# A Toeplitz convolution's DRAM copies, regrouped by pair of heads

## The diff under test

`shifts` was laid out [copy, head, 640 values], so the 16 copies of one head lay 80 KB apart and each copy of a batch was one run of 40 KB. It is now [pair of heads, copy, 1280 values]: the 16 copies of one head lie 5 KB apart, and the copying DMA reads and writes runs of 5 KB, 128 of them for a batch. The loads have the same count, sizes, slots and order; only their addresses in DRAM differ.

```diff
@@ copy_kernels, load_toeplitz @@
                 rows = kpad[bass.ds(n * BATCH, BATCH)]
-                src = bass.AP(tensor=rows.tensor, offset=rows.offset, ap=[[0, SPREAD], [KROW, BATCH], [1, KROW]])
-                sp.dma_start(shifts[:, bass.ds(n * BATCH, BATCH)], src).then_inc(s_kr, 16)
+                src = bass.AP(tensor=rows.tensor, offset=rows.offset,
+                              ap=[[2 * KROW, BATCH // 2], [0, SPREAD], [1, 2 * KROW]])
+                sp.dma_start(shifts[bass.ds(n * BATCH // 2, BATCH // 2)], src).then_inc(s_kr, 16)
...
-                    ap = shifts[0, h:h + 1, P:KROW]
+                    ap = shifts[q, 0, KROW * (h % 2) + P:KROW * (h % 2) + P + L]
                     src = bass.AP(tensor=ap.tensor, offset=ap.offset,
-                                  ap=[[H * KROW - FALL, SPREAD], [-1, FALL], [1, L]])
+                                  ap=[[2 * KROW - FALL, SPREAD], [-1, FALL], [1, L]])
...
-    shifts = nc.dram_tensor("shifts", (SPREAD, H, KROW), mybir.dt.float32, kind="Internal").ap()
+    shifts = nc.dram_tensor("shifts", (H // 2, SPREAD, 2 * KROW), mybir.dt.float32, kind="Internal").ap()
```

## What the kernel has to compute

```python
def _L1_cond_ref(u, log_dt, C, log_A_real, A_imag, D, length):
    K = _get_kernel(log_dt, C, log_A_real, A_imag, Lq)      # (32 heads, 512)
    n = 2 * Lq
    kf = jnp.fft.rfft(K, n=n)
    uf = jnp.fft.rfft(u, n=n)
    y = jnp.fft.irfft(uf * kf[None], n=n)[..., :Lq]         # causal convolution
    y = y + u * D[:, None]
    mask = (jnp.arange(Lq)[None, :] < length[:, None]).astype(u.dtype)
    return y * mask[:, None, :]
x = x + _L0_cond_ref(x, itok_B_0_7, L0_cond_W, L0_cond_Wr, L0_cond_A, L0_cond_B)
x = x + _L1_cond_ref(x, L1_cond_log_dt, L1_cond_C, L1_cond_log_A_real, L1_cond_A_imag, L1_cond_D, itok_B_78_3631)
```

## Where the time went without the edit

| | us |
|---|---|
| time, median of 2 (118.47 to 119.79) | 119.13 |
| the profiled execution | 118.08 |
| its span | 116.3 |
| PE busy in the span | 111.3 (96%) |
| DVE busy | 86.0 (74%) |
| load of `g` from `shifts`, 32 times 256 KB, median from issue to landing | 6.0 |
| copy `kpad` to `shifts`, 2 times 640 KB, median | 4.1 |

### One profiled run, no edit

How to read it: one execution, slowest core, us unless ns; L and a number is a source line. 1 busy time by engine, 2 the same in 40 slices (tenths; PEclk the granted TensorE clock), 3 DMA queues, 4 the chain that set the end, 5 groups by cost and what they waited for, 6 DMA issues and landing times.

```text
span 116.3 us, 2929 instructions
## 1 busy us (share of the span) xinstructions
PE 111.3 (96%) x1170; PEld 92.3 (79%) x1170; DVE 86.0 (74%) x213; ACT 41.7 (36%) x77; POOL 22.7 (19%) x59
## 2 busy tenths in 40 slices
PE   4999999999999979999999999999999999999991
PEld 4988788888888858888788888877888888888880
DVE  0076847798988899999799971534389989898852
ACT  5045803631851526994207239407201010101100
POOL 4115000200587895300003400003000000000000
PEclk9999999999999999999999999999999999999999
DMA  2898999000000000000006089999163999999954
GB/s 75 177 343 271 411 434 364 22 6 3 0 0 0 3 0 0 8 0 0 0 11 225 6 269 283 280 295 287 45 225 99 276 330 341 361 392 366 393 193 161
DMA packets 10702, 20.23 MB, mean 174 GB/s; under 512 B 2176, under 2 KB 2976, under 8 KB 10272
## 3 DMA queue, kind: packets, MB, share of 16 engines
q1 hardware_dynamic: 10544, 19.98, 52.7%
q10 hardware_dynamic: 144, 0.07, 0.2%
HBM read 15.76 MB, written 5.59 MB: 184 GB/s over the span
## 4 chain that ended last, share of the span: by engine, by line
PE 77%; DVE 17%; issue 2%; ACT 1%; POOL 1%; POOLq 0%; DVEq 0%
PE cv L803 11%; PE bank L753 6%; PE bank L755 6%; PE bank L756 6%; PE cv L805 6%; PE cv L847 4%; PE bank L740 3%; PE bank L743 3%; PE bank L746 3%; PE cv L814 3%; PE cv L811 3%; PE bank L767 3%; PE bank L769 2%; PE bank L768 2%; DVE tmp L452 2%; PE ps_h L714 2%
## 5 line engine op out<-in xcount | busy, mean ns | idle before, releaser
L753 PE MATMUL bank<-x_hi,w_hi 128*128 128x512 f32 x48 | 19.0, 396 | 0.0
L756 PE MATMUL bank<-x_lo,w_hi 128*128 128x512 f32 x48 | 18.7, 390 | 0.0
L755 PE MATMUL bank<-x_hi,w_lo 128*128 128x512 f32 x48 | 18.7, 389 | 0.0
L803 PE MATMUL cv<-x,g 128*64 128x256 f32 x120 | 18.1, 380 | 0.0
L365 ACT ACTIVATE x<-bank 128x512 f32<-128x512 f32 x16 | 9.6, 599 | 15.2 <-PE bank L769 14.0
L459 DVE TENSOR_TENSOR x_lo<-x,x_hi 128x512 fp32r<-128x512 f32 x16 | 12.6, 823 | 2.0 <-ACT x_hi L318 2.0
L302 POOL TENSOR_TENSOR x<-x 128x512 f32<-128x512 f32 x4 | 6.7, 1676 | 31.9 <-ACT x L365 31.9
L805 PEld LDWEIGHTS cv<-x,g 128*64 128x64 f32 x120 | 8.6, 137 | 4.4
L590 DVE COPY_PREDICATED x<-mask,cv 128x512 f32<-128x512 int32 (+1 forms) x16 | 11.4, 717 | 0.5
L805 PE MATMUL cv<-x,g 128*64 128x128 f32 x120 | 11.7, 273 | 0.0
L585 DVE TENSOR_TENSOR cv<-cv,both 128x256 f32<-128x256 f32 x15 | 6.5, 433 | 6.3 <-PE cv L814 6.3
(11 more groups left out here) (185 smaller groups left out, 208.1 us busy)
## 6 DMA issues: line engine op xcount, KB each, us to landing
g<-shifts SPq DMA_DIRECT2D x32, 256.0 KB, 6.0
y<-x SPq DMA_DIRECT2D x15, 256.0 KB, 5.5
x<-xt SPq DMA_DIRECT2D x3, 1024.0 KB, 9.3
shifts<-kpad SPq DMA_DIRECT2D x2, 640.0 KB, 4.1
w_f<-wt SPq DMA_DIRECT2D x4, 256.0 KB, 6.1
x<-xt SPq DMA_DIRECT2D x4, 256.0 KB, 6.3
a_f<-at SPq DMA_DIRECT2D x1, 256.0 KB, 6.9
b_f<-bt SPq DMA_DIRECT2D x1, 256.0 KB, 5.3
```

The source lines that it names most:

```text
L753: T.matmul(bank[o][:], w_hi[:, k, P * o:P * (o + 1)], x_hi[:, t % 2, k], start=(k == 0), stop=False)
L755: T.matmul(bank[o][:], w_lo[:, k, P * o:P * (o + 1)], x_hi[:, t % 2, k], start=False, stop=False)
L756: last = T.matmul(bank[o][:], w_hi[:, k, P * o:P * (o + 1)], x_lo[:, t % 2, k], start=False, stop=False)
L803: T.matmul(acc[c0:c0 + HALF, i], g[:, slot, i, c0:c0 + HALF], xh, start=True, stop=False)
```

## Measured

The edit cost 1.5% of the run time.

| | before | after |
|---|---|---|
| time, median, us | 119.26 (118.04 to 120.24, 10 runs) | 121.35 (119.94 to 122.81, 11 runs) |
| ratio, with 95% interval | | 1.0154 (1.0096 to 1.0211) |
| the profiled execution, us | 118.08 | 121.68 |
| its span | 116.3 | 119.9 |

A forecast was written before the change was run, and what follows sets the result against it. The prediction took TensorE to bound the kernel where the change acts, with arithmetic and transfers unchanged and loads at nearly the old rate: 119.13 + 0 = about 119.0 us, range 117.9 to 121.4 us.

The forecast's parts named there:

- TensorE bounds the kernel, and waits for no transfer, so nothing is to be gained: In the convolution TensorE is busy 4.00 of every 4.00 us; faster loads would only wait in their slots, gain zero.
- The copy becomes 128 runs of 5 KB and should still take about its 4.1 us: Copy of 640 KB into `shifts`: time unchanged at about 4.1 us; half a microsecond more would not move the end.
- Slack of a load about 0.5 us: Load issued from 92.13 us lands at 99.8, VectorE wants it near 100.3; a load up to 8% slower is absorbed.
- The strongest way to slower is that copies 5 KB apart collide: Sixteen streams within 80 KB of DRAM collide: loads 20% longer, 3.0 us less 0.5 slack, end near 121.6 us.
- No change, 119.0 us: Whole kernel: loads at nearly the old rate, 119.13 + 0; chance of within 2% 0.77, slower by over 2% 0.17.

## Afterwards

### Why the prediction was wrong

The main cause of the slowdown, by 1.5% (1.0096 to 1.0211), is the order of dimensions in the DMA that copies the kernels 16 times, and not where the copies lie. Its outermost dimension went from 16 copies to 8 pairs of heads, and the DMA then used half of the engine time: DMA share 0.49 to 0.51 at 203 to 204 GB/s, and 5.8 and 5.9 us for a copy in place of 4.1. With that loop order put into the old layout alone, the kernel took 120.99 us, ratio 1.0213 (1.0116 to 1.0311). With the loops of the changed kernel swapped, copies outermost, and the same addresses and loads, it took 119.6 us, ratio 1.0011 (0.9958 to 1.0063), and the share in the copy was 0.99 at 394 GB/s. The Trainium skill, page "DMA: Bandwidth & Descriptors", section "Why a DMA increments its semaphore by 16 and not by 1", says that a copy is given the largest number of engines up to 16 that divides the slowest dimension of both its sides. By that rule this copy has 8 engines. The trace agrees: the share is 0.5, eight steps of the copy's semaphore come at its end where sixteen came before, and the copies whose outermost dimension was 16 took 3.9 to 4.2 us.

Step by step:

- **"TensorE bounds the kernel, and waits for no transfer, so nothing is to be gained": right.** No variant was faster beyond its interval; the four with the full copy rate lie between 0.9981 and 1.0011.
- **"The copy becomes 128 runs of 5 KB and should still take about its 4.1 us": this step failed.** It measured 5.77 and 5.89 us. The step looked at the size of the runs, which hardly mattered (128 runs of 5 KB took 4.1 us, 256 of 2.5 KB took 3.9 and 4.2 us, all over an outermost 16), and not at the extent of the outermost dimension, which the diff shows: `BATCH // 2` is 8. The two copies at +1.67 and +1.76 us are 3.4 of the 4.5 us by which the later loads were issued late, since one queue issues everything in order.
- **"Slack of a load about 0.5 us": too small, which did not cause the miss.** It took the median landing, and what VectorE needs. The pair that it names, issued at 92.13, had landed at 99.5, and TensorE began it at 100.95, 1.4 us later; for the pair before it, pair 9, it is 97.4 and 98.95, 1.6 us. VectorE works only 0.7 us ahead of TensorE in time (pair 9's first difference starts at 98.27), and it can be late on its differences without TensorE being late: with the 16 heads outermost in the copy of the old layout it waited 0.4 us for a load, and TensorE for none. Loads issued 1.7 us later (copies 2.5 KB apart, an outermost 16) stopped nothing, ratio 0.9998. In the changed kernel pair 9 was issued 4.5 us later and landed 3.7 us later, at 101.1, which is 2.2 us after the 98.95 of before; TensorE, itself 0.3 us behind by then, stood still for 1.8 us. With the new loop order in the old layout, 3.9 us later on the queue, it stood still for 1.9 us.
- **"The strongest way to slower is that copies 5 KB apart collide": wrong as the mechanism, and by luck the time that it gave, 121.6 us, is close to the measured 121.35.** Loads from copies 5 KB apart did move 263 in place of 279 GB/s over the 8 us from 69 to 77, but copies even closer, 2.5 KB, left the time unchanged. Agreement of a number is no evidence for its cause.
- **"No change, 119.0 us": missed by 2.3 us.** The measured 121.35 lies just inside the stated range, whose upper end is 121.4, but what was forecast is no change, and the change is clear of the noise. The term of the sum that was mis-sized is the copy: predicted 0, measured 3.4 us of delay on the queue, with 1.0 us more from the start and from the stretch between the copies. The changed kernel's profile shows 2.4 us of it on TensorE, 2.0 at pair 9 and 0.4 over the next four pairs.

What stays open: the 0.73 us more between the issue of the first load and that of the second copy. Both the placement and the loop order lengthen this stretch. With an outermost 16 it took 18.6, 18.8 and 18.1 us with the copies 80, 80 and 10 KB apart, but 19.5 and 20.1 us with 2.5 and 5 KB; with the new loop order it took 19.4 us at 80 KB and 19.3 us at 5 KB. So close copies can delay the queue by 0.9 to 1.5 us on their own, which is about the slack: at 2.5 KB TensorE did not stop, at 5 KB with the loops swapped it stopped once for 0.7 us in the profiled execution, and neither shows in the times. All of this, the lower rate of the loads at 2.5 and 5 KB included, rests on one profile for each kernel. Open too is the pause of 0.6 us in the changed kernel's pair 13, where nothing is waited for.

### What to carry to other kernels

When a DMA's pattern is rewritten, look first at the extent of its outermost dimension: going from 16 to 8 here cost 1.1 to 1.8 us on a 640 KB copy, and swapping two loops gave it back without moving a byte elsewhere. Other extents were not run. In the profile it shows as a DMA share near 0.5 with nothing else running. A copy that no engine waits for can still be on the path: what is issued in order behind it on the same queue carries its delay to the loads, and it is exposed as soon as it is more than the loads' slack, here 1.6 us from a landing to TensorE's first use.

### What the runs showed of the hardware that was not expected

- The length of the runs in a DRAM to DRAM copy hardly mattered between 2.5 and 40 KB: 640 KB took 3.9 and 4.2 us in 256 runs of 2.5 KB, 4.1 in 128 of 5 KB, 4.0 in 64 of 10 KB, and 4.1 in runs of 40 KB.
- Halving the engines lengthened the copy by 1.1 to 1.8 us and not by 4.1, since only a part of the 4.1 us moves data. From the first packet to the end of the last it took 2.0 to 2.5 us with an outermost 16, and 3.3 to 3.9 us with 8. The rest, some 2 us, hardly changed (4.14 - 2.02 = 2.12 and 5.77 - 3.87 = 1.90 us, first copies in runs of 5 KB).
- With an outermost 16 the copy raised its semaphore in sixteen steps at its end; with 8, in one step 1.1 to 1.2 us after the issue and eight at the end. A part of the count is therefore no sign that data has landed.
- Reading overlapping rows from 16 copies gave 279 to 287 GB/s with the copies 10 or 80 KB apart, and 253 to 265 with them 2.5 or 5 KB apart. No mechanism was tested for it.
